# Transposing the second feed-forward input by DMA instead of TensorE, in two of four groups

**Profiler page.** One profiled execution on the slowest core, in us unless ns is written; L12 is line 12 of the kernel. 1 busy time (PEld: TensorE's weight loads), 2 busy tenths in 40 slices (PEclk: granted clock), 3 DMA queues, 4 the chain that ended last, 5 costly groups with the idle time before them and its releaser, 6 DMA issues.

```text
span 224.9 us, 5073 instructions
## 1 busy us (share of the span) xinstructions
PE 195.9 (87%) x1702; PEld 151.0 (67%) x1702; DVE 160.1 (71%) x422; ACT 145.7 (65%) x355; POOL 57.1 (25%) x94
## 2 busy tenths in 40 slices
PE   7658999899969998999999999999968998858544
PEld 4326999547959973598998647889963676723433
DVE  1888413364897324979998687999968877799972
ACT  1882488589835286999844889996446281498502
POOL 6307104952000312430213233011421100253100
PEclk9996999999999999999999999999996999996975
DMA  5997000004000000040000006100001000000002
GB/s 152 334 263 194 6 3 1 0 3 188 3 0 3 0 3 0 13 181 0 3 0 3 0 3 178 58 4 3 0 3 47 0 3 0 1 0 1 3 22 71
DMA packets 10268, 9.84 MB, mean 44 GB/s; under 512 B 2050, under 2 KB 8416, under 8 KB 9860
## 3 DMA queue, kind: packets, MB, share of 16 engines
q1 hardware_dynamic: 9534, 9.36, 13.5%
q0 software_dynamic: 48, 0.13, 0.2%
q10 hardware_dynamic: 662, 0.03, 0.2%
HBM read 8.45 MB, written 1.07 MB: 42 GB/s over the span
## 4 chain that ended last, share of the span: by engine, by line
PE 50%; DVE 27%; ACT 11%; issue 6%; DMA 3%; POOL 1%; SPq 1%; DVEq 0%; ACTq 0%
PE bank L1445 7%; PE bank L1386 5%; DVE amax L1166 4%; PE bank L1388 4%; PE bank L1387 4%; PE bank L1414 3%; PE bank L1560 3%; PE bank L1517 3%; PE bank L1519 3%; PE bank L1518 3%; DMA x_tok<-in_x 3%; DVE c_grp L931 2%; PE bank L1571 2%; ACT h_buf L668 2%; PE bank L1487 2%
## 5 line engine op out<-in xcount | busy, mean ns | idle before, releaser
L548 ACT ACTIVATE hid<-bank,slot_bias 128x128 f32<-128x128 f32 x128 | 36.3, 375 | 20.2 <-PE bank L1388 14.7
L1445 PE MATMUL bank<-down,hid 128*128 x256 | 35.3, 281 | 0.0
L1386 PE MATMUL bank<-x_hi,up_hi 128*128 128x128 f16 (+1 forms) x144 | 30.5, 243 | 2.5 <-DVE up_lo L818 1.5
L1445 PEld LDWEIGHTS bank<-down,hid 128*128 128x128 f32 x256 | 31.1, 192 | 0.5 <-issue 0.3
L1387 PE MATMUL bank<-x_lo,up_hi 128*128 128x128 f16 (+1 forms) x144 | 30.4, 242 | 0.0
L1388 PE MATMUL bank<-x_hi,up_lo 128*128 128x128 f16 (+1 forms) x144 | 30.4, 242 | 0.0
L1386 PEld LDWEIGHTS bank<-x_hi,up_hi 128*128 (+1 forms) x144 | 14.5, 101 | 5.6 <-issue 4.2
L437 POOL TENSOR_TENSOR y_r<-y_ms,minus_half 128x4 f32<-128x4 f32 (+1 forms) x5 | 5.3, 1059 | 50.6 <-DVE y_ms L1097 50.6
L1031 DVE SCALAR_TENSOR_TENSOR xbc<-bank,conv_w_sb,xbc 128x508 f32<-128x508 f32 (+2 forms) x24 | 16.2, 728 | 0.6 <-ACT xbc L602 0.5
L1061 DVE TENSOR_TENSOR_SCAN mixer<-dA_bc,ident 128x512 f32<-128x512 f32 x12 | 14.1, 1218 | 3.5 <-DMA dA_bc<-dA_dram 3.5
L1414 PE MATMUL bank<-down,hid_s 128*128 128x128 f32 x128 | 16.5, 281 | 0.0
(11 more groups left out here) (276 smaller groups left out, 487.1 us busy)
## 6 DMA issues: line engine op xcount, KB each, us to landing
dA_bc<-dA_dram SPq DMA_DIRECT2D x3, 1024.0 KB, 4.6
x_tok<-in_x SPq DMA_DIRECT2D x4, 256.0 KB, 4.2
up_nat<-in_L_cond_ew SPq DMA_DIRECT2D x1, 1024.0 KB, 8.2
out_dram<-y_out SPq DMA_DIRECT2D x3, 256.0 KB, 2.3
w_nat<-in_L_ffn_w SPq DMA_DIRECT2D x2, 256.0 KB, 4.0
in_nat<-in_L_attn_in_proj_w SPq DMA_DIRECT2D x1, 384.0 KB
up_nat<-in_L_cond_sw SPq DMA_DIRECT2D x1, 256.0 KB, 6.0
down<-in_L_cond_sw SPq DMA_DIRECT2D x1, 256.0 KB, 8.5
```

What stands on the lines that cost most here:

```text
L548: ins = act.activation(hid[:, u % 4, at], bank[u % 2][:, at], ACT.Gelu_apprx_tanh, bias=slot_bias[:, b, k, c:c + 1], scale=1.0 / (XS * WS))
L1386: mm(dst, w_hi, m_hi, start=True, stop=False)
L1445: ins = mm(dst, hid[:, u % 4, c * L:(c + 1) * L], down[:, bass.ds(e_at[u] + c * DM, DM)], start=(c == 0), stop=(c == HC - 1))
```

**Old kernel.**

| What | Value |
|---|---|
| Time, median of 3 runs | 227.05 us (226.99 to 227.56) |
| The profiled execution's own time | 226.62 us |
| Its span | 224.9 us |
| TensorE (PE) busy | 195.9 us, 87% |
| VectorE (DVE) busy | 160.1 us, 71% |
| ScalarE (ACT) busy | 145.7 us, 65% |
| The chain of work that ended last, by engine | PE 50%, DVE 27%, ACT 11%, issue 6%, DMA 3% |
| DMA queue q1 (SyncE's), share of the 16 engines' span | 13.5% |
| Granted TensorE clock, mean | 0.96 |

**Computes.**

```python
def bitlinear(x, w, b):
    xq = act_quant(rmsnorm(x))          # per token: round(x * 127 / max|x|), -128 to 127
    wq = weight_quant(w)                # ternary weights
    return jnp.einsum('bsd,fd->bsf', xq, wq) + b
h = bitlinear(x, w1, b1)                # 128 -> 512 features
h = jax.nn.gelu(h, approximate=False)
return bitlinear(h, w2, b2)             # 512 -> 128 features
```

**Change tried.** For groups 0 and 1, whose feed-forward runs in turns 1 and 2, SyncE starts sixteen DMA transposes of 128x128 bf16 blocks, four per sequence as `q2` becomes ready, straight from `q2` to `q2_T`. TensorE's transposes and VectorE's copies of these groups are gone; groups 2 and 3 in the tail keep theirs. `ffn_down` and the next writer of `q2` wait for the transfers' semaphore `q2T_in`, and `ffn_up`, which shares PSUM banks 6 and 7 with the old transposes, waits for VectorE's readers of the products instead.

```diff
+        def by_dma(g):
+            return 16 * FC * GB * (g + 1)
+
+        def turned(g):
+            return (g - (LAST - 1)) * GB
...
+            def transpose_q2(g):                      # SyncE
+                for b in range(GB):
+                    sp.wait_ge(s["q2_ready"], g * GB + b + 1)
+                    if g and b == 0:
+                        sp.wait_ge(s["o_psum"], g)
+                    for c in range(FC):
+                        sp.dma_start(q2_T[:, b, c * L:(c + 1) * L], q2[:, b, c * P:(c + 1) * P], transpose=True)\
+                            .then_inc(s["q2T_in"], 16)
...
             for g in range(LAST):
                 spread_decays(g)
                 if g >= 2:
                     send(g - 2)
+                if g >= 1:
+                    transpose_q2(g - 1)
...
             def whole_2(g, b):                        # VectorE
                 dve.wait_ge(s["q2_f_ready"], g * GB + b + 1)
                 if g:
-                    dve.wait_ge(s["q2T_psum"], g * GB)
+                    dve.wait_ge(s["q2T_in"], by_dma(g - 1))
...
                 add_residual(g)
                 if f >= 0:
                     scales_out(f, 1)
-                    copy_q2_T(f, 0)
-                    copy_q2_T(f, 1)
                 second_parts(e, 0)
-                if f >= 0:
-                    copy_q2_T(f, 2)
-                    copy_q2_T(f, 3)
                 largest_1(g)
...
             def ffn_up(g, b):                         # TensorE
...
                     elif g:
-                        pe.wait_ge(s["q2T_ready"], g * GB)
+                        pe.wait_ge(s["h_pre_ready"], g * GB)
...
             def ffn_down(g, p=None):
                 if p is None:
-                    pe.wait_ge(s["q2T_ready"], (g + 1) * GB)
+                    if g < LAST - 1:
+                        pe.wait_ge(s["q2T_in"], by_dma(g))
+                    else:
+                        pe.wait_ge(s["q2T_ready"], turned(g + 1))
...
                 slot_down(e, 5, e_at)
-                if f >= 0:
-                    transpose_q2(f, 0)
-                    transpose_q2(f, 1)
-                else:
+                if f < 0:
...
                 mix_condition(g)
-                if f >= 0:
-                    transpose_q2(f, 2)
-                    transpose_q2(f, 3)
                 if e < LAST:
                     shared_up(e + 1, 0)
```

More of the change, by code:

```diff
@@ L244, in build @@
             rT_psum rT_ready e_psum e_ready ssq1 rr1 q1_ready q1T_psum q1T_ready h_psum h_pre_ready h_act_ready
-            ssq2 rr2 q2_f_ready q2_ready q2T_psum q2T_ready o_psum y_out_ready""".split()
+            ssq2 rr2 q2_f_ready q2_ready q2T_psum q2T_in q2T_ready o_psum y_out_ready""".split()
         s = {n: sem(n) for n in names}
@@ L678, in copy_q2_T @@
             def copy_q2_T(g, b):
-                act.wait_ge(s["q2T_psum"], g * GB + b + 1)
+                act.wait_ge(s["q2T_psum"], turned(g) + b + 1)
                 if g:
@@ L1177, in whole_2 @@
                 if g:
-                    dve.wait_ge(s["q2T_psum"], g * GB)
+                    dve.wait_ge(s["q2T_in"], by_dma(g - 1))
                 v.tensor_scalar(q2[:, b, :], h_of(g)[:, b, :], MAGIC, None, ALU.subtract).then_inc(s["q2_ready"], 1)
             def copy_q2_T(g, b):
-                dve.wait_ge(s["q2T_psum"], g * GB + b + 1)
+                dve.wait_ge(s["q2T_psum"], turned(g) + b + 1)
                 if g:
@@ L1654, in transpose_q2 @@
                 else:
-                    pe.wait_ge(s["q2T_ready"], g * GB + b - 1)
+                    pe.wait_ge(s["q2T_ready"], turned(g) + b - 1)
                 for c in range(FC):
@@ L1670, in ffn_down @@
                     if p is not None:
-                        pe.wait_ge(s["q2T_ready"], g * GB + b + 1)
+                        pe.wait_ge(s["q2T_ready"], turned(g) + b + 1)
                     for c in range(FC):
```

**Estimate beforehand.** The prediction took TensorE's in-order stream to set the pace, with ffn_down waiting for sixteen queued transfers: 116.6 + 14.4 + 1.3 = 132.3 us, 6.9 us later a turn, 14 in all, giving 240 us, range 227 to 256.

**Effect.** The kernel now needs 14.2% more time.

The changed kernel takes 260.03 us (median of 4 runs, 256.45 to 261.56) where the kernel before takes 227.02 us (median of 4). One of the changed kernel's four executions, the one of 261.56 us, was a slow one and is left out of the ratio of the two kernels, which is 1.1418, with a 95% interval of 1.1302 to 1.1535. The changed kernel is slower by a seventh, and above the range given.

What follows compares the result with a forecast made beforehand.

Steps and rivals of the forecast that it cites:

- The place where it acts, and that nothing can run ahead of the wait: At ffn_down in TensorE's in-order stream, ahead of the next group's projections: little of a delay there is recovered.
- The gain of the removed transposes and copies: On TensorE's path, the second eight transposes and their wait for a copy: 1.1 us saved a turn, about 2 in all.
- The pace of the transposes: On the transfers' queue, 0.9 us per transposing transfer, between the bounds: ffn_down 6.9 us later a turn, 14 in all.
- the upper bound: Each transpose holds the path for 1.3 us, a small transfer's wait: ffn_down 13.3 us later a turn, 27 in all.
- The lower bound: Transposes leave the queue like plain loads, one every 0.48 us: sixteen take 7.7 us, ffn_down starts near 125.6 us.
- the level case: At the plain loads' pace of 0.48 us, ffn_down starts near 125.6 us, about level with 125.36 before.
- A lower granted clock after the idle could add to it: On TensorE after its wait at ffn_down: a lower clock could lengthen the delay; no size given.
- The way to the other side: Transposes leave the queue every 0.32 us, land by 123 us, the 2 us gain stays: 225 us; faster given 0.13.

**Why the time came out above the range.**

The forecast was 240 us, between 227 and 256; the kernel took 260.03, where the kernel before took 227.02.

What decides the time: `ffn_down`, the second feed-forward product, stands in TensorE's stream ahead of everything of the next group, and with the change it waits for sixteen transposing transfers that one queue starts one behind the other. Each holds SyncE's queue for 1.23 us, whether its block is 128x128 or half of that, while the DMA engines are 12% busy. In the first of the two turns the sixteen need 22.4 us from the first issue to the last landing, but the first issue comes only 7.4 us before TensorE is at the product, and 6.7 us in the second. TensorE stood still for 29.8 us in the two turns.

The bill, over the stretch from the second turn's decay transfer to the end (131.7 us before, 162.5 after, 30.8 more): `ffn_down` starts 13.7 us later in one turn and 14.2 in the other, 27.9 together, and what follows it is 1.25 and 1.61 us longer, 2.9 together. Another 2.8 us of the two traces' difference lie ahead of the first transpose, in a clock granted lower while the weights came in. A kernel with the same program up to there (its transposed blocks halved) reached that point earlier than the kernel before, so this isn't the change's.

- *The place where it acts, and that nothing can run ahead of the wait*: held. With all transfers running but `ffn_down` not waiting for them the kernel took 230.97 us instead of 260.03. In the trace it reached the first of the two products just as early as with no transfer at all. With the wait in place none of the delay was made up behind it, as the bill shows.
- *The gain of the removed transposes and copies, 1.1 us a turn, 2 us in all*: about the right size. With neither engine transposing the same stretch was 1.7 us shorter than before, 1.5 of them in the first of the two turns. The medians, 226.77 us against 228.26, are too scattered to confirm it.
- *The pace of the transposes, "I take 0.9 us"*: this is the step that failed, and it is the mis-sized term. An instruction took 1.23 us of the queue and the next came 0.04 us later, 1.27 us. The forecast had bounded it by 0.48 us, the spacing of the first loads, and 1.3 us, the wait for a small transfer, and had chosen between them; the measurement lies at the upper bound, whose 13.3 us a turn is what came (13.7 and 14.2). At 0.9 us the delay was put at 14 us instead of 28.
- *The lower bound itself*: also too low. With plain copies in place of the transposes, of the same blocks at the same places, one took 0.60 us of the queue and the kernel 239.14 us: 11.0 us more over the same stretch than before. Even without transposing, the level case was out of reach.
- *"A lower granted clock after the idle could add to it"*: named, but not in the sum. With TensorE kept at work on 66 idle products in each stall, `ffn_down` started just as late, its sixteen products took 1.07 us instead of 1.89, and the stretch was 3.8 us shorter. Of that 1.3 us lie right behind the first stall and bring that part back to its time before; the rest is mostly in the tail, where the clock falls at times in the kernel before too, so how much of it the second stall caused isn't shown. With what followed the stalls and the slower start, the upper bound's 254 us (227 + 27) comes to 260 (254 + 2.9 + 2.8), beyond the range's end of 256.
- *The way to the other side, sixteen issues at 0.32 us each*: 0.32 us is what a lone plain issue takes. In a row of sixteen no transfer came near it: the fastest plain one took 0.47 us, the fastest transposing one 1.11.

That the time is a fixed one per instruction was tried from both sides. With half as many whole blocks (8 a turn, the others read as they were) the first wait fell from 15.1 to 4.2 us and the kernel took 238.01 us. With twice as many half blocks (32 a turn) it rose to 35.3 us and the kernel took 296.93 us.

The Trainium skill, "VectorE: DVE Perf Modes", section "The three transpose paths", puts a 128x128 bf16 transpose through the DMA at 1309 ns. The trace agrees if that is read as the time that each adds when they follow one another: 1.27 us, with 2.3 us from the start of an issue to its landing. By that figure the sixteen take an estimated 20.9 us, where the two turns showed 21.28 and 20.25. The Trainium skill, "Advanced Engine Details and Errata", section "X-Bar Transpose (TRN2)", says that "TRN2 transpose DMAs are as fast as regular DMAs". For single blocks of 32 KB the measurement decides otherwise, 1.23 against 0.60 us of the queue.

What stays open: whether fewer, larger transposing instructions, or a place for `ffn_down` later in TensorE's stream, would let the small gain through. Neither was tried.

**What to carry to other kernels.**

The work that moved here from an engine to the DMA was paid per instruction on the queue that starts it. For another such move, count the transfers, multiply by the time that one holds the queue, and set that against the window between the producer's end and the consumer's place in its stream. Here 16 x 1.27 us met a window of 7 us, to win 1.5 and 0.6 us in the two turns. Price an unseen transfer by a row of its own kind or by the dearest of the bounds, and add what a stall does to the clock behind it and to the transfers that stand behind it in the same queue.

**What the runs showed of the hardware that was not expected.**

- A transposing transfer takes 1.23 us of SyncE's queue for 128x128 bf16 and 1.23 us for 64x128, so the size of these blocks doesn't matter; a plain one of the same block takes 0.60 us. For some 1 us of the transposing instruction's time the DMA engines are almost idle (1% busy).
- No slowing of the engines' work by the transfers showed beside them: with them running and nobody waiting, `ffn_down` started 30.63 us behind the decay transfer and the next decays were ready 9.42 us later, as with none. What they do hold up is the queue: the decays' transfer stood behind them and VectorE's scan waited 4.98 us.
- After a stall of 15 us on TensorE its next sixteen products took 1.89 us instead of 1.06, at half the granted clock (0.50), and from their start to the next turn's decay transfer it was 10.69 us instead of 9.44. With TensorE kept at work instead of idle the two figures are 1.07 and 9.43 us.
- The clock in the first 30 us differs between executions of nearly the same program (0.74 and 0.58 in one, 0.95 and 0.88 in the other, over the same two stretches) and moved everything behind it by 2.8 us.
